# The bias of a product-key search moved from its own matmuls into a row of the folded keys

### Which function is being tuned?

```python
h = h + attn(layernorm(h), w_q, w_kv, w_out)
queries = layernorm(h)                                     # (16, 144, 128)
qh = (q_tok @ Wq.T + bq).reshape(-1, 8, 2, 64)             # 8 heads, two halves of 64
sub_scores = jnp.einsum('nhcf,hcef->nhce', qh, keys)       # 128 keys of each half
s, idx = jax.lax.top_k(sub_scores, 8)
all_scores = s[:, :, 0, :, None] + s[:, :, 1, None, :]     # best 8 of 64 pairs per head
...
x = gelu(einsum('nd,nhkd->nhk', q_tok, w_down[indices]))
out = einsum('nhk,nhkd->nd', x * softmax(best_s), w_up[indices])
```

### Which lines change?

A layer norm's 128 components sum to zero, so the last one is minus the sum of the other 127. The change subtracts Wq's last column from the other columns, on GpSimd, and puts bq in the place of the last column; the folded keys then hold the bias in their last row. The copy of `q2T` to SBUF writes 1 into the last row, by a scale of 0 and a bias of 1 for that partition. The dense tiles, whose products need the last component itself, get a second copy, `q2Td`. The bias matmuls, their split and the rows are gone. The fold runs head by head, and its copy out of PSUM is in two halves, around the copy of the first q and k. The first step gets 8 filler matmuls at `work(0)`.

```diff
-            link(nc.gpsimd.memset(own[:], 0.0))
-            for r in range(3):
-                link(nc.gpsimd.affine_select(out=own[:], ...))
             nc.gpsimd.iota(number[:], ...).then_inc(s_const, 1)
+            pool.wait_ge(s_ffn_w, 48)
+            link(nc.gpsimd.tensor_tensor(wqf[:, :, 0:D - 1], wqf[:, :, 0:D - 1],
+                                         wqf[:, :, D - 1:D].to_broadcast([P, PH, D - 1]), ALU.subtract))
+            nc.gpsimd.tensor_copy(wqf[:, :, D - 1:D], bqf[:].unsqueeze(2)).then_inc(s_wqf, 1)
...
+                fold(0)
                 act.wait_ge(s_qk_p, f + 1)
                 nc.scalar.copy(qkT[:].rearrange("p g n -> p (g n)"), B[:]).then_inc(s_qk, 1)
+                fold(1)
...
-                nc.scalar.copy((q2T if dense is None else q2Td)[:], B[:, 2 * P:3 * P]).then_inc(s_q2T, 1)
+                ins = nc.scalar.activation(q2T[:], B[:, 2 * P:3 * P], ACT.Identity, bias=ident[:, D - 1:D],
+                                           scale=tri[:, D - 2:D - 1])
+                ins.then_inc(s_q2T, 1)
+                if dense is not None:
+                    nc.scalar.copy(q2Td[:], B[:, 2 * P:3 * P]).then_inc(s_q2Td, 1)
...
-            act.wait_ge(s_fold, 1)
-            nc.scalar.copy(mt[:].rearrange("p c n -> p (c n)"), A[:].rearrange("p a n -> p (a n)")).then_inc(s_fold_c, 1)
-            project(0, patch=0)
+            def fold(c):
+                act.wait_ge(s_fold, 1)
+                nc.scalar.copy(mt[:, c, :], A[:, 2 * c:2 * c + 2, :].rearrange("p a n -> p (a n)")).then_inc(s_fold_c, 1)
+            project(0, patch=0, fold=fold)
...
-                if patch == 0:
-                    (VectorE's split of the bias into bparts, and the product brows)
...
-                pe.wait_ge(s_ffn_w, 48)
-                for c in range(2):
-                    r = slice(c * HALF, (c + 1) * HALF)
-                    for h in range(PH):
+                pe.wait_ge(s_wqf, 1)
+                for h in range(PH):
+                    for c in range(2):
+                        r = slice(c * HALF, (c + 1) * HALF)
                         last = mm(A[:, 2 * c + h // 4, ...], wqf[r, h, :], keysT[r, h, :], ...)
...
                 if patch != 0:
                     pe.wait_ge(s_topk, f)
+                else:
+                    pe.wait_ge(s_fold_c, 2)
...
-                if patch == 0:
-                    fold_bias()
...
-                if patch == 0:
-                    turn_bias()
...
-                inputs = q2T if dense is None else q2Td
                 for a in range(4):
-                    mm(A[:, a, :], inputs[:], mt[:, a // 2, (a % 2) * 512:(a % 2 + 1) * 512], start=True, stop=False)
-                    mm(A[:, a, :], ones_b[0:3 * 2 * PH, :], brows[:, 4 * a:4 * a + 4, :]..., start=False,
+                    mm(A[:, a, :], q2T[:], mt[:, a // 2, (a % 2) * 512:(a % 2 + 1) * 512], start=True,
                        stop=True).then_inc(s_sc_p, 1)
...
-            step(0, 0, [None] * 3, filled(0, 0, 12, 0, 0, 0, 0, 0), patch=0, ahead=(1, 1))
+            step(0, 0, [None] * 3, filled(8, 0, 12, 0, 0, 0, 0, 0), patch=0, ahead=(1, 1))
```

More of the change, by code:

```diff
@@ L91, in program @@
         mt = sb("mt", [P, 2, PH * E])
[L92 to L95, removed]
         ones_b = sb("ones_b", [P, P], BF16)
-        ident_b = sb("ident_b", [P, P], BF16)
         ident = sb("ident", [P, P])
@@ L197, in program @@
         s_fold, s_fold_c = sem("s_fold"), sem("s_fold_c")
-        s_bias_split, s_bias = sem("s_bias_split"), sem("s_bias")
+        s_wqf = sem("s_wqf")
         s_emb_read, s_cur_k, s_vpa = sem("s_emb_read"), sem("s_cur_k"), sem("s_vpa")
@@ L206, in program @@
         s_h1, s_q2, s_q2T_p, s_q2T, s_sc_p = sem("s_h1"), sem("s_q2"), sem("s_q2T_p"), sem("s_q2T"), sem("s_sc_p")
-        s_topk, s_dif, s_ex = sem("s_topk"), sem("s_dif"), sem("s_ex")
+        s_topk, s_dif, s_ex, s_q2Td = sem("s_topk"), sem("s_dif"), sem("s_ex"), sem("s_q2Td")
         s_idx, s_res = sem("s_idx"), sem("s_res")
@@ L390, in _ @@
                                              pattern=[[width, n]], channel_multiplier=-1))
-            link(nc.gpsimd.memset(own[:], 0.0))
-            for r in range(3):
-                link(nc.gpsimd.affine_select(out=own[:], in_=own[:], compare_op=ALU.not_equal, fill=1.0,
-                                             base=-2 * PH * r, pattern=[[-1, 2 * PH]], channel_multiplier=1))
             nc.gpsimd.iota(number[:], pattern=[[1, P]], base=0, channel_multiplier=0,
                            allow_small_or_imprecise_dtypes=True).then_inc(s_const, 1)
+            pool.wait_ge(s_ffn_w, 48)
+            link(nc.gpsimd.tensor_tensor(wqf[:, :, 0:D - 1], wqf[:, :, 0:D - 1],
+                                         wqf[:, :, D - 1:D].to_broadcast([P, PH, D - 1]), ALU.subtract))
+            nc.gpsimd.tensor_copy(wqf[:, :, D - 1:D], bqf[:].unsqueeze(2)).then_inc(s_wqf, 1)
             def gather(t):
@@ L468, in gelu_dense, with project @@
                                          ACT.Gelu_apprx_tanh).then_inc(s_gelu, 1)
-            def project(f, patch=None, b=None, fill=nothing):
+            def project(f, patch=None, b=None, fill=nothing, fold=nothing):
                 act.wait_ge(s_xnT_p, f + 1)
@@ L866, in _ @@
             nc.vector.tensor_copy(vpa[:, :, DH:DH + 1], own_h[:].unsqueeze(2))
-            nc.vector.tensor_copy(ident_b[:], ident[:]).then_inc(s_ones, 1)
             dve.wait_ge(s_emb, 1)
@@ L916, in fold_keys @@
                 last.then_inc(s_fold, 1)
[L918 to L930, removed]
             def sum_up(t, j, q):
@@ L966, in products @@
                 for s in slices:
+                    if s == 0:
+                        pe.wait_ge(s_q2Td, i + 1)
                     w = table(i, s, 0)
@@ L1004, in project @@
                 fill(6)
-                if patch == 0:
-                    pe.wait_ge(s_fold_c, 1)
                 pe.wait_ge(s_qk, f + 1)
@@ L1065, in step @@
                 pe.wait_ge(s_q2T, f + 1)
-                if patch == 0:
-                    pe.wait_ge(s_bias, 1)
                 if wgt:
                     pe.wait_ge(s_wgt, wgt[1])
-                inputs = q2T if dense is None else q2Td
                 for a in range(4):
-                    mm(A[:, a, :], inputs[:], mt[:, a // 2, (a % 2) * 512:(a % 2 + 1) * 512], start=True, stop=False)
-                    mm(A[:, a, :], ones_b[0:3 * 2 * PH, :], brows[:, 4 * a:4 * a + 4, :].rearrange("p n e -> p (n e)"), start=False,
+                    mm(A[:, a, :], q2T[:], mt[:, a // 2, (a % 2) * 512:(a % 2 + 1) * 512], start=True,
                        stop=True).then_inc(s_sc_p, 1)
```

### Where does the old version spend its time?

The page is one execution under the profiler, slowest core; times in us unless marked ns, Lnnn a source line. Parts: engine busy times, 40 slices in busy tenths (PEclk is TensorE's granted clock), DMA queues, the critical chain, the costliest instruction groups (busy, mean ns, idle before and its releaser), DMA issues.

```text
span 1168.7 us, 21297 instructions
## 1 busy us (share of the span) xinstructions
PE 986.3 (84%) x6557; PEld 739.0 (63%) x6557; DVE 898.7 (77%) x4795; ACT 553.7 (47%) x1427; POOL 774.5 (66%) x789
## 2 busy tenths in 40 slices
PE   8887885889976898976798987698987698987999
PEld 6344444677754676763677674567674467774777
DVE  2875989696789697789788679789688969598550
ACT  2103355564354565245556244756344747427570
POOL 1077777777777777757776766776775777775700
PEclk8897888899977899978899979799988889998999
DMA  2033353687743587743577744377753378673764
GB/s 86 3 102 104 102 153 106 211 274 231 225 150 108 171 273 251 242 124 107 154 243 248 241 130 135 106 251 255 231 184 121 104 227 282 217 240 102 250 202 156
DMA packets 98691, 207.48 MB, mean 178 GB/s; under 512 B 19473, under 2 KB 24338, under 8 KB 98578
## 3 DMA queue, kind: packets, MB, share of 16 engines
q0 software_dynamic: 36864, 100.71, 29.2%
q1 hardware_dynamic: 61138, 105.15, 26.9%
q10 hardware_dynamic: 576, 0.26, 0.1%
HBM read 204.87 MB, written 1.18 MB: 176 GB/s over the span
## 4 chain that ended last, share of the span: by engine, by line
PE 60%; DVE 24%; ACT 7%; issue 6%; POOL 3%; DMA 0%; DVEq 0%
PE X L973 16%; PE X L984 15%; PE ACC L939 10%; DVE stage L703 6%; PE A L960 5%; DVE stage L702 5%; PE A L1072 4%; DVE rows L608 3%; POOL rows L408 3%; DVE top_i L637 3%; ACT rows L448 2%; PE B L1048 2%; DVE top L634 1%; PE A L1073 1%; PE X L903 1%
## 5 line engine op out<-in xcount | busy, mean ns | idle before, releaser
L408 POOL DMA_INDIRECT rows<-in_table,idx x768 | 770.7, 1004 | 331.6 <-issue 233.5
L448 ACT ACTIVATE rows<-rows,vals 128x128 f32<-128x128 f32 x768 | 229.5, 391 | 10.9 <-DVE vals L616 10.9
L960 PE MATMUL A<-stage 64*128 64x128 f32 x1536 | 136.0, 336 | 103.9 <-issue 59.5
L973 PE MATMUL X<-q2Td,stage 128*128 128x128 f32 x1536 | 201.4, 293 | 19.2 <-ACT stage L467 19.2
L973 PEld LDWEIGHTS X<-q2Td,stage 128*128 128x128 f32 x1536 | 196.0, 206 | 29.3 <-issue 26.9
L939 PE MATMUL ACC<-rows,ident 128*128 128x512 f32 x384 | 199.0, 659 | 10.5 <-ACT rows L448 10.4
L960 PEld LDWEIGHTS A<-stage 64*128 64x128 f32 x1536 | 120.5, 236 | 120.6 <-issue 72.6
L984 PEld LDWEIGHTS X<-stage,gd 128*128 128x128 f32 x1536 | 174.8, 192 | 5.3 <-issue 5.3
L984 PE MATMUL X<-stage,gd 128*128 128x128 f32 x1536 | 176.8, 275 | 0.0
L714 DVE TENSOR_TENSOR gd<-gd,stage 128x512 f32<-128x512 f32 x192 | 126.0, 690 | 63.4 <-ACT stage L467 62.6
L467 ACT ACTIVATE stage<-X 128x512 f32<-128x512 f32 x192 | 114.0, 596 | 123.6 <-PE X L973 123.6
(11 more groups left out here) (152 smaller groups left out, 881.7 us busy)
## 6 DMA issues: line engine op xcount, KB each, us to landing
stage<-in_down_t SPq DMA_DIRECT2D x192, 256.0 KB, 4.3
stage<-in_up_t SPq DMA_DIRECT2D x192, 256.0 KB, 3.9
rows<-in_table,idx POOLq DMA_INDIRECT x768
h<-in_txt SPq DMA_DIRECT2D x16, 64.0 KB, 2.8
gd<-in_patches SPq DMA_DIRECT2D x1, 768.0 KB
out<-res SPq DMA_DIRECT2D x10, 64.0 KB
gd<-in_wq_ffn SPq DMA_DIRECT2D x1, 512.0 KB, 6.0
gd<-in_keys SPq DMA_DIRECT2D x1, 512.0 KB, 6.4
```

Source lines behind the costliest of these rows:

```text
L408: nc.gpsimd.indirect_dma_start(rows[:, k, :], None, table, bass.IndirectOffsetOnAxis(ap=idx[:, j, k:k + 1], axis=0)).then_inc(s_rows[c], 16)
L448: ins = nc.scalar.activation(up, up, ACT.Copy, scale=vals[:, k:k + 1])
L960: last = mm(A[:, 2 * (s % 2) + h, n * P:(n + 1) * P], hot_i[r, buf, n, :], hot_w[r, buf, n, :], start=True, stop=True)
L973: last = mm(X[:, s % 2, n * P:(n + 1) * P], w[:, n, :], q2Td[:], start=True, stop=True)
```

### How fast was the old version?

| | before |
|---|---|
| time, median of three | 1171.5 us (1169.68 to 1172.91) |
| the profiled execution's time | 1170.41 us |
| its span | 1168.7 us |
| mean granted TensorE clock | 0.901 |
| busy: TensorE matmul, VectorE | 986.3 us (84%), 898.7 us (77%) |
| busy: GpSimd, ScalarE | 774.5 us (66%), 553.7 us (47%) |
| chain that ended last | TensorE 60%, VectorE 24%, ScalarE 7%, issue 6%, GpSimd 3% |
| TensorE line L1073 in that chain | 1% |

### Did it help?

Run time went down by 1.7%.

The time falls from 1171.5 us to 1150.87 us (median of four, 1149.66 to 1157.98; the longest of them ran at a mean granted clock of 0.883, the profiled one at 0.896). The ratio is 0.9834, with a 95% interval of 0.9815 to 0.9853. The profiled execution took 1150.44 us, its span is 1148.7 us, 20.0 us less than before.

The account below looks back on a forecast made before the run. TensorE's in-order queue was taken to mostly set the pace, with 60% of the chain of waits (VectorE 24%). From 1171.5 us, 5 for the start and 10 for the steps were subtracted, giving 1156.5 us, range 1146 to 1167.

Parts of the forecast that it names:

- The start gives 5 us: First step, before the search: with bias-column matmuls replaced by fillers and a copy moved, the first gather starts about 5 us earlier.
- Its own list: Start's terms: about 3.3 us from bias-column matmuls, 1.5 from the folded keys' copy, 0 to 1 subtraction cost, 1 search bias matmuls.
- Each step drops four matmuls of 0.32 us, 1.3 us in all: Search in each of 18 steps: four bias matmuls of 0.32 us leave the chain, 1.3 us per step, 23 in all.
- Of 23 us in all steps, 10 are kept: All 18 steps: of 23 us dropped, 10 taken as gain, citing about 12 us on the chain and the q2T copy.
- The halving: Steps: 23 us cut to 10, since the line has 1% of the chain and gathers wait only 45.4 us for summing.
- The strongest way to the other side is the clock: TensorE's clock: mean grant falling from 0.90 to 0.88 would add about 22 us, ending near 1178; chance of slower 0.06.
- The copy of `q2T` with a scale and a bias costs 0.1 us more: Steps: the copy of q2T, now with a scale and a bias, may cost 0.1 us more.

### Why the time fell by 20.6 us, and the prediction was right for reasons half wrong

The time fell from 1171.5 to 1150.9 us. The main cause: the bias matmuls stood on the path of every search. With them alone left out the kernel took 1149.0 us, 22.4 us less than before. The rebuilt start is worth 8.3 us by itself: with a matmul of the old shape put back in every bank the changed kernel took 1163.05 us. The two together should give 30.7 us and gave 20.6, because about 10 us were given back to TensorE's clock in the second half: with filler matmuls, whose results nobody reads, in two pauses of TensorE behind five of the six dense steps, the changed kernel took 1140.5 us, 30.9 us less than before.

The forecast was 1156.5 us, from 1146 to 1167, and 1150.9 us lies inside. Point by point:

- *The start gives 5 us.* Right in kind, too small; alone it gave 8.3 us. Its own list held up: the 32 bias-column matmuls of the first step, less the fillers, were put at 3.3 us, and the way from the attention's scores to the attention output shortened by 3.5 us. The copy of the folded keys, moved out of the way, was put at 1.5 us; the attention's scores began 2.8 us earlier, which is 1.4 us beside the faster fold. Two gains were not on it. The fold's 32 matmuls, in alternation on the two halves of the rows, took 2.06 and not 3.50 us, at a full granted clock in both. And the granted clock between 20 and 32 us rose from 0.50 to 0.72, so the attention output took 1.93 and not 3.60 us. GpSimd's subtraction took 1.88 us, ended ahead of the fold and cost nothing, the low end of the 0 to 1 us estimated.
- *Each step drops four matmuls of 0.32 us, 1.3 us in all.* Too small. The four banks of a step's scores took 5.57 us in the first step and take 3.70 us, so the scores lost 1.9 us. The bf16 bias matmul cost more than its own 0.32 us on the chain: beside it the fp32 product of a bank, two matmuls in the trace, held the engine 1.05 us, and without it 0.86 us.
- *Of 23 us in all steps, 10 are kept.* This is the step that failed, and by luck two errors cancelled in it. The halving leaned on the 1% that the bias matmuls' line had of the chain of waits, about 12 us, and on the gathers having little to wait for; with the bias matmuls alone left out the gain was 22.4 us, nearly the whole 23. A line's share of the chain counts only its own time on it. It left out that the fp32 product beside it became 0.19 us a bank faster; that VectorE's searches start earlier may add to it, which was not measured apart. That the change nevertheless kept only some 12 us was the clock's doing. It was not the gathers': with fillers GpSimd's wait for the sums fell from 33.1 to 22.5 us while the time fell.
- *The strongest way to the other side is the clock: a mean grant of 0.88 would cost 22 us.* Right in kind, wrong in size and in place. The mean grant of TensorE's clock went from 0.901 to 0.896 only and about 10 us were lost, but they were lost for the most part in one passage: after the third dense step (step 8 of 0 to 17) and the two dense steps that follow it the grant was 0.54 over 22 us, where it had been 0.69, and the attention output there took 3.4 and not 1.9 us. The lead over the kernel before stood at 18.8 us in step 8 and 18.6 us in step 17. With eight fillers in each of the two pauses of that passage the grant was 0.77 to 0.84, the lead grew to 28.7 us by step 17, and the time was 1140.5 us. The kernel before won only 2.4 us by the same fillers; in two of its groups of three steps the third step lost to the clock what the first two had won.
- *The copy of `q2T` with a scale and a bias costs 0.1 us more.* It costs 0.19 us, 0.46 and not 0.27 us. The Trainium skill, in "ScalarE: Activation LUTs", section "What ACT_TABLE_LOAD costs", puts each per-partition pointer operand at about 93 ns, and two such operands agree with this case's 0.19 us.

The Trainium skill, in "TensorE: Matmul & The Clock Gate", section "What's actually happening", says that the throttled state is the default and that "activity releases the throttle". The runs agree: matmuls of no use in the pauses raised the grant in the passage from 0.54 to between 0.77 and 0.84. But taking matmuls out does not by itself lower the grant: with the bias matmuls alone left out it stayed at 0.69 to 0.77 there.

What stays open is why the long drop begins at the third dense step. The kernel with the bias matmuls alone left out passes the same place with less lead and without the drop, so the place of the passage in time may matter; no run shows it. From step 8 on a group of three steps takes 180.9 us before the change, after it, and with rows of zeros added, and 177.4 to 177.6 us with the bias matmuls alone left out and with fillers after the change; with fillers before the change it takes 179.0 to 180.9 us. So a shorter search did not by itself shorten the group, and what sets these lengths is open too. The fold's order was not tried alone; its 1.44 us is read from the traces.

### What carries over to other kernels?

A small matmul between large ones is priced by the distance between its neighbours with and without it (0.51 us a bank here), not by its own duration (0.32 us on the chain). Before a gain on TensorE is added up over a loop, look at the granted clock in the loop's pauses: two parts worth 22.4 and 8.3 us gave 20.6 together, and 80 filler matmuls in ten pauses brought back the rest. A lead that stops growing, step by step against the kernel before, shows where to look.

### What did the runs show of the hardware?

A change that shortens other work can leave the same matmuls slower: 32 matmuls after a dense step took 3.11 us before the change and 3.79 us after it, 16 others 1.92 and 3.44 us, at a grant of 0.69 and 0.54 over the passage, with nothing changed in them or in the pauses beside them. One bf16 matmul in each bank of scores slowed its fp32 neighbours from 0.86 to 1.05 us a pair; with a matmul of its shape that adds zeros put back, the 5.57 us for four banks were back too. And 64-row matmuls took 0.064 us each (2.06 us for 32) when they alternated between the two halves of the rows, against 0.109 us (3.50 us) half by half, at a granted clock of 1.00 in both. The Trainium skill, in "TensorEngine Tiling (Array Packing)", section "Key Properties", says that different tiles can load weights and multiply in parallel. This trace agrees, with a factor of 1.7, but the alternating matmuls also write to two PSUM banks in turn, and no run separates the two.
